# Context attention: VectorE's low parts of the attention outputs ahead of the clip, and the second pair of output tiles one step later

## What was changed

On VectorE, `split_out` is now issued ahead of the step's `clip` and no longer behind it, in steps 3 and 8. For the second pair of output tiles (2 and 3) every piece of the output work stands one step later on all three engines: `norm_out` and `turn_out` in step 6 in place of 5, `turn_back` and ScalarE's `split_out` in step 7 in place of 6, VectorE's `split_out` in step 8 in place of 7, `project_out` and `add_out` in step 9 in place of 8. The first pair stays in its steps.

```diff
--- before.py
+++ after.py
@@ -1639,17 +1639,18 @@
 
             for c in range(-1, NCH + 1):
                 for i in range(NI):
+                    if c >= 1 and i in (3, 8):
+                        t = 0 if i < 5 else 2
+                        split_out(c - 1, t)
+                        split_out(c - 1, t + 1)
                     if c + 1 < NCH and i < TC * NG:
                         clip(c + 1, i)
                     if c >= 1:
-                        t = 0 if i < 5 else 2
-                        if i in (1, 5):
+                        t = 0 if i < 6 else 2
+                        if i in (1, 6):
                             norm_out(c - 1, t)
                             norm_out(c - 1, t + 1)
-                        if i in (3, 7):
-                            split_out(c - 1, t)
-                            split_out(c - 1, t + 1)
-                        if i in (4, 8):
+                        if i in (4, 9):
                             add_out(c - 1, t)
                             add_out(c - 1, t + 1)
                         if i == 9 and c % 2 == 0 and c < NCH:
@@ -1758,7 +1759,7 @@
                     if c >= 1:
                         if i == 0:
                             keep_outs(c - 1, 2)
-                        if i in (2, 6):
+                        if i in (2, 7):
                             t = 0 if i < 5 else 2
                             split_out(c - 1, t)
                             split_out(c - 1, t + 1)
```

## What the kernel has to compute

```
q = (layernorm(x) @ Wq + bq)          # 16 heads of width 16
k = (ctx @ Wk + bk);  v = (ctx @ Wv + bv)
attn = softmax(clip(q k^T / 4, -10000, 10000))      # over 77 keys
x = x + (attn @ v) @ Wo + bo
```

## Baseline

| | us |
|---|---|
| median of 3 runs | 2741.07 (2739.92 to 2742.2) |
| the profiled execution's own time | 2738.09 |
| its span, first to last instruction | 2736.4 |
| passes 1 to 6 of the context attention's loop | 1028.06 to 1229.46 |
| pass 7, then pass 8 and the end of the stage | 1229.46 to 1263.3 |
| mean granted TensorE clock of the span | 0.969 of 2.4 GHz |

### One profiled run, no edit

How to read it: one execution, slowest core, us unless ns; L and a number is a source line. 1 busy time by engine, 2 the same in 40 slices (tenths; PEclk the granted TensorE clock), 3 DMA queues, 4 the chain that set the end, 5 groups by cost and what they waited for, 6 DMA issues and landing times.

```text
span 2736.4 us, 32350 instructions
## 1 busy us (share of the span) xinstructions
PE 2497.5 (91%) x12000; PEld 1862.2 (68%) x12004; DVE 1470.3 (54%) x2807; ACT 1338.6 (49%) x2219; POOL 277.2 (10%) x217
## 2 busy tenths in 40 slices
PE   3699999999956678888999999999999999999999
PEld 2355555655533455556888888888888888888887
DVE  5555555545388656664565555444444444444444
ACT  2355555545357454444655444444444444444444
POOL 4111010100023244430000000000000000000000
PEclk9699999999978789999999999999999999999999
DMA  2000000000010000002000000000000000000000
GB/s 89 0 1 1 1 1 1 1 1 1 1 32 1 18 18 2 2 1 51 8 12 12 12 12 12 12 12 12 12 12 12 12 12 16 13 12 1 9 24 31
DMA packets 48288, 33.94 MB, mean 12 GB/s; under 512 B 22736, under 2 KB 43652, under 8 KB 48004
## 3 DMA queue, kind: packets, MB, share of 16 engines
q1 hardware_dynamic: 48132, 31.87, 4.1%
HBM read 27.26 MB, written 4.19 MB: 11 GB/s over the span
## 4 chain that ended last, share of the span: by engine, by line
PE 53%; DVE 0%; DMA 0%; ACT 0%; issue 0%; DVEq 0%
PE psum L2266 26%; PE psum L2281 18%; PE psum L2283 9%; PE psum L2241 0%; PE psum L1020 0%; DMA first<-in_L_ffn_W_dram 0%; PE psum L2249 0%; ACT WS L2169 0%; DVE X L2107 0%; DVE X L2113 0%; DVE ZE L1010 0%; DVE zT_lo L2045 0%; ACT zT_hi L2174 0%; DVE WS L2032 0%; ACT hF L2201 0%; ACT GT L2180 0%
## 5 line engine op out<-in xcount | busy, mean ns | idle before, releaser
L2281 PE MATMUL psum<-WS,hS_hi 128*128 128x512 f32 x2048 | 748.8, 399 | 0.0
L2201 ACT ACTIVATE hF<-psum,b 128x512 f32<-128x512 f32 x512 | 352.8, 689 | 727.8 <-PE psum L2266 727.7
L2083 DVE TENSOR_TENSOR hS_lo<-hF,hS_hi 128x512 fp32r<-128x512 f32 x512 | 348.4, 690 | 665.6 <-ACT hS_hi L2204 665.1
L2266 PE MATMUL psum<-zT_hi,WS 128*128 128x512 f32 x2048 | 643.2, 395 | 2.5 <-DVE zT_lo L2045 2.5
L2283 PE MATMUL psum<-WS,hS_lo 128*128 128x256 f32 x2048 | 573.0, 280 | 0.0
L2281 PEld LDWEIGHTS psum<-WS,hS_hi 128*128 128x128 f32 x2048 | 384.3, 188 | 99.8 <-DVE X L2113 10.1
L2283 PEld LDWEIGHTS psum<-WS,hS_lo 128*128 128x128 f32 x2048 | 386.1, 189 | 21.3
L2266 PEld LDWEIGHTS psum<-zT_hi,WS 128*128 128x128 f32 x2048 | 349.2, 188 | 70.4 <-issue 2.8
L2204 ACT ACTIVATE hS_hi<-psum,b 128x512 fp32r<-128x512 f32 x512 | 349.1, 682 | 0.0
L2266 PE MATMUL psum<-zT_lo,WS 128*128 128x512 f32 x1024 | 319.9, 393 | 0.0
L888 PE MATMUL psum<-PR,V 128*65 128x512 f32 (+1 forms) x576 | 295.0, 593 | 0.0
(11 more groups left out here) (331 smaller groups left out, 2985.1 us busy)
## 6 DMA issues: line engine op xcount, KB each, us to landing
first<-in_L_ffn_W_dram SPq DMA_DIRECT2D x64, 256.0 KB, 2.7
X<-in_x_dram SPq DMA_DIRECT2D x4, 1024.0 KB, 11.5
out_dram<-X SPq DMA_DIRECT2D x8, 512.0 KB, 2.9
QB<-RW SPq DMA_DIRECT2D x128, 0.5 KB, 1.7
b<-in_L_ffn_b_dram SPq DMA_DIRECT2D x1, 1024.0 KB, 5.8
H<-in_L_ffn_w_down_dram SPq DMA_DIRECT2D x1, 704.0 KB, 6.6
H<-in_L_ffn_w_gate_dram SPq DMA_DIRECT2D x1, 640.0 KB, 4.3
H<-in_L_ffn_w_up_dram SPq DMA_DIRECT2D x1, 640.0 KB, 5.5
```

What stands on the lines that cost most here:

```text
L2083: dve.tensor_tensor(hS["lo"][:, m % NH, :], hF[:, m % 2, :], f32(hS["hi"][:, m % NH, :]), ALU.subtract).then_inc(s["hs"], 1)
L2201: act.activation(hF[:, m % 2, :], bank[4 + m % 2][:], ACT.Gelu_apprx_tanh, bias=bias)
L2266: i = pe.matmul(bank[4 + m % 2][:], w1(x, e % 2, kk, f), zT[y][:, kk, c * CH:(c + 1) * CH], start=j == 0, stop=j == 5)
L2281: pe.matmul(bank[t].rearrange("p (x d) -> p x d", x=2), hS["hi"][:, m % NH, t * P:(t + 1) * P], w2_both(e % 2, f), start=f == 0, stop=False)
```

## Timing with the edit

The kernel now needs 0.51% less time.

| | before | changed |
|---|---|---|
| median, 6 runs each, us | 2739.99 (2737.61 to 2742.2) | 2724.97 (2723.43 to 2731.51) |
| profiled execution, us | 2738.09 | 2725.47 |
| passes 1 to 6, us | 201.40 | 184.96 |

The ratio of the runs is 0.9949, with a 95% interval of 0.9936 to 0.9962: 14 us of 2740, between 10 and 18; the two medians are 15.0 us apart. The forecast was 15.7 us, and 2725.4 us.

A forecast was written before the change was run, and what follows sets the result against it. TensorE, busy 91%, was taken as the bound, with about 4 us of gaps a pass from waits set by order. 6 x 2.55 = 15.3, plus 0.4, is 15.7 us off 2741.07: 2725.4 us; 8-in-10 range 2720 to 2732.

The forecast's parts named there:

- First pair: 0.83 us a pass: Step 4: with low parts ahead of step 3's clip, the projection follows the scores directly, saving 0.83 us a pass.
- The cover: Step 3: the first low parts' 0.75 us lie in VectorE's wait for scores, with 1.0 us to spare.
- Second pair: 1.77 less 0.05: Second projection, one step later: TensorE arrives at 1152.99, VectorE allows 1153.04; of the 1.77 us wait 0.05 is left.
- The end of a pass: A chain from TensorE's last weigh through keep_outs and exponential moves with TensorE; the exponential has 2.2 us to spare.
- The statistics: 0.4 us: Behind passes 2 and 4: next clip 2.56 us into the pass, was 2.78; 0.2 us better in two passes.
- The rival in which the bias's add goes first: Passes 2 and 4: q part waits for GpSimd's add, 2.1 us lost twice, 2730.0 us; first two rivals 0.12 together.
- Sum: Whole kernel: 15.3 us from six passes plus 0.4 from the statistics, 15.7 us off the median, giving 2725.4 us.
- The slower rival: Start of a pass: the clock stays at 1.2 GHz; a whole pass of it gives 2754 us; chance 0.04.
- the 1.6 us that fewer gaps might have saved: Clock fall at the start of a pass costs 1.6 us; by the skill, fewer gaps could save it, 17.3 in all.

The follow-up runs named there:

- the run two steps later: Against the changed kernel, the second pair's turn out, normalisation, turn back, low part, projection and add one further step later: 2758.04 us, ratio 1.0063 to the kernel before.
- the second buffer: Second pair two steps later as well, plus a second buffer for group 0's weighed sums, so step 5's copy needn't wait for turn_out: 2749.65 us, ratio 1.0034.
- the run with the spread statistics: Changed kernel with last exponential ahead of the copy, and statistics behind passes 2 and 4 spread over the next pass, closing in step 8: 2721.01 us, ratio 0.9931.
- the exponential stood first: Changed kernel with ScalarE's last exponential ahead of the copy of weighed sums: 2715.5 us, ratio 0.9916; likewise with second pair not moved: 2717.02 us, ratio 0.9909.
- the fastest kernel: Exponential ahead of the copy and statistics spread over the next pass, their closing operations moved to step 4 of the pass after: 2708.0 us, ratio 0.9871.

## Looking back

### Why the prediction was right

*First pair: 0.83 us a pass.* Measured 0.91. The step was right, and its term 0.1 us short: here, behind the scores, a projection that starts without having waited holds TensorE 1.42 us (1134.88 to 1136.30), against 1.52 with the wait (1140.98 to 1142.50 before). Behind a turned piece it holds 1.51 to 1.54 us in passes 1 to 7 of both kernels, with a wait or without. The cover held.

*Second pair: 1.77 less 0.05.* Scores of step 7 to the projection took 3.90 us against 3.91 forecast, and low parts to projection 0.47. The size was right, and the mechanism works: the run with the later step and the old order took 1.70 us off. But I took the later step as what gives the time, and it wasn't needed: the run without it has the same passes. Either half removes the second wait. The trace of before had it:

```profile
1151.53 0.92 DVE L1615 TENSOR_SCALAR PS<-psum,lim 128x616 f32<-128x616 f32 x1 [1.66 <-PE psum L1846]
```

```profile
1149.76 0.66 ACT L1747 ACTIVATE oS_hi<-psum 128x256 fp32r<-128x256 f32 x2
```

The clip of step 7 waited 1.66 us for its scores, and the high parts were done at 1150.42, in that wait. So beside the new order the later step is worth nothing in this kernel, and costs 0.35 us behind the statistics.

*The end of a pass.* It moved with TensorE; the exponential had room. What I did not see is that ScalarE's copy of step 5 got a new releaser. It was hidden by some 0.3 us, and the run two steps later shows what it costs without cover (2.35 us a pass).

*The statistics: 0.4 us.* The clip came 2.55 us into the pass, forecast 2.56. The rival in which the bias's add goes first did not occur in any of six cases. Its kind of loss is real, though: with the second buffer the add had started first and the q part took 2.59 us where it took 1.44 in the passes without, and in the run with the spread statistics the q part stood behind small operations that GpSimd's subtraction and masked keys had held up, and TensorE waited 4.04 us.

*Sum.* 6 x 2.69 and 2 x 0.2 are 16.5, and the passes give 201.40 - 184.96 = 16.44 us, against 15.7 forecast. The profiled executions differ by 12.6 us. The rest lies outside passes 1 to 7, where the engines' rows are the same: pass 1 starts 1.34 us later in the changed kernel's profile (1029.40 against 1028.06), and from the end of pass 7 to the end of the span it takes 1486.27 us against 1483.87. The 26 us behind pass 7, before and changed:

```profile
1252.53:1278.53 26.00, 17.21 (x74) 12.05 (x74) 14.73 (x35) 11.39 (x20) 0.19 (x2) 0.74 0.43 93
```

```profile
1237.43:1263.43 26.00, 19.25 (x70) 13.26 (x70) 13.36 (x30) 10.42 (x19) 0.19 (x2) 0.61 0.41 81
```

The mean granted clock is 0.74 in the one and 0.61 in the other: it fell 3.4 us behind the end of pass 7 in the changed kernel and 7.4 before, and came back later (23.9 us behind it, against 21.1). Over the eleven profiles of this study the start of pass 1 lies between 1027.3 and 1033.1 us, ahead of anything that was edited, and the time behind pass 7 between 1483.0 and 1486.5. The four kernels in which the second pair is not moved have 1483.4 to 1483.9 there, the seven others 1483.0 to 1486.5; whether the move has a part in it stays open, since pass 8 holds the same rows in the same order in all of them. The same is open for the late starts. So 2725.4 was met within 0.5 us partly by luck. The passes gave 0.7 us more than forecast, the rest of the program took back 1.4 by the medians (16.4 against 15.0), how much of it by the clock is not shown, and the median that I started from, 2741.07, was 1.1 us above that of the six runs.

*The slower rival.* The clock fell once in the six passes, as before, so the 1.6 us that fewer gaps might have saved did not come in this profile. In the profiles of the other kernels it fell in none to three of the six, and in five only in the kernel two steps later, where waits had been added.

### What to carry to other kernels

Where an engine waits for an operation whose input is long there, look first at what stands ahead of it in its own row: an operation of 0.75 us put into a wait of that row took away two waits of TensorE, and the move of the second pair beside it added nothing (0.25 us a pass once the exponential stood first). Split such a change in two before believing both halves. And small VectorE operations weren't small beside GpSimd's instructions: check what GpSimd does at the place, as six operations that take 1.2 us from first to last took 5.6.

### What the runs showed of the hardware

A VectorE subtraction of 1024 columns with two SBUF inputs that was issued during GpSimd's subtraction ended 1.08 to 1.09 us after it, and went ahead of GpSimd's next instruction, in all six cases of the changed kernel; the bias's add behind it took 3.34 us, against 2.35 in pass 4 of the kernel before, where the add had started first. Operations on 8 columns beside GpSimd's instructions took 1.1 to 2.3 us in place of 0.17, the longest one of a single fp32 input (L1651, 2.29 us).

A gap of TensorE of 1.80 us at the start of a pass was followed by a fall from 2.4 to 1.2 GHz in one pass of six, before and changed alike, in one profile each; in the kernel with the second pair two steps later, where a gap of 2.35 us or more stands in each pass beside that one, and one ahead of the projection in five, it fell in these five. In the profile of the fastest kernel, which has neither gap, the clock stayed at 2.4 GHz through all six passes.
